# Experts of a small transformer: a unit's place products one unit later on TensorE, the rounding of sums one unit later on VectorE

**Trace summary.** How to read it: one execution, slowest core, us unless ns; L and a number is a source line. 1 busy time by engine, 2 the same in 40 slices (tenths; PEclk the granted TensorE clock), 3 DMA queues, 4 the chain that set the end, 5 groups by cost and what they waited for, 6 DMA issues and landing times. The chain is left out here.

```text
span 1282.8 us, 28258 instructions
## 1 busy us (share of the span) xinstructions
PE 954.0 (74%) x10886; PEld 744.1 (58%) x10886; DVE 984.6 (77%) x2194; ACT 674.2 (53%) x1281; POOL 754.2 (59%) x406
## 2 busy tenths in 40 slices
PE   3555221499996579999899999998999630299997
PEld 1221120398896236666666667666767530199996
DVE  5598778578886448888988888888888668578876
ACT  2786220143341357777777878777877440044342
POOL 0364200444430499999999999999999000254450
PEclk9898555599999579999999999999999855599999
DMA  8000020111110139999999999999999720011111
GB/s 310 1 0 1 1 70 0 28 31 32 28 28 2 49 69 180 178 176 175 170 181 181 174 163 175 177 173 173 176 175 169 125 71 0 18 34 47 33 49 34
DMA packets 319524, 123.72 MB, mean 96 GB/s; under 512 B 292640, under 2 KB 310048, under 8 KB 319136
## 3 DMA queue, kind: packets, MB, share of 16 engines
q1 hardware_dynamic: 315296, 112.99, 48.8%
q0 software_dynamic: 4096, 8.92, 3.0%
HBM read 18.84 MB, written 6.55 MB: 20 GB/s over the span
## 5 line engine op out<-in xcount | busy, mean ns | idle before, releaser
L906 POOL DMA_INDIRECT xg<-xn,idx x128 | 142.8, 1116 | 260.4 <-DVE y_lo L1028 115.0
L1254 PE MATMUL psO<-v_hi,pT_hi 128*128 128x128 f16 x1152 | 202.5, 220 | 17.5 <-DMA pT_lo<-p_lo 14.6
L1262 DVE TENSOR_REDUCE nmax<-psS 128x1 f32<-128x1024 f32 (+7 forms) x256 | 182.3, 748 | 27.4 <-PE psS L1205 27.4
L1254 PE MATMUL psO<-v_hi,pT_lo 128*128 128x128 f16 x1152 | 202.4, 220 | 0.0
L1254 PE MATMUL psO<-v_lo,pT_hi 128*128 128x128 f16 x1152 | 202.3, 220 | 0.0
L1307 ACT ACTIVATE psS<-psS,nmax 128x1024 f32<-128x1024 f32 (+7 forms) x256 | 184.2, 723 | 12.7 <-DVE nmax L1262 12.6
L1270 DVE TENSOR_TENSOR p_lo<-psS,p_hi 128x1024 f16<-128x1024 f32 x144 | 173.3, 1203 | 0.1
L1315 ACT ACTIVATE p_hi<-psS 128x1024 f16<-128x1024 f32 x144 | 147.2, 1022 | 4.9 <-DMA pT_lo<-p_lo 4.3
L1203 PE MATMUL psS<-qk_hi,qk_hi 128*128 128x512 f16 (+3 forms) x384 | 126.0, 328 | 31.1 <-POOL qk_lo L1481 20.2
L1472 POOL TENSOR_TENSOR turned<-straight,cos 128x1024 f32<-128x1024 f32 x48 | 113.0, 2354 | 54.9 <-ACT straight L1324 54.9
L1254 PEld LDWEIGHTS psO<-v_hi,pT_hi 128*128 128x128 f16 x1152 | 113.3, 98 | 33.2 <-DMA pT_lo<-p_lo 22.6
(11 more groups left out here) (230 smaller groups left out, 2885.9 us busy)
## 6 DMA issues: line engine op xcount, KB each, us to landing
swapped<-straight SPq DMA_DIRECT2D x96, 256.0 KB, 4.3
xn<-xs SPq DMA_DIRECT2D x8, 544.0 KB, 5.6
w_raw<-in_w SPq DMA_DIRECT2D x2, 2048.0 KB, 10.5
pT_lo<-p_lo SPq DMA_TRANSPOSE x144, 3.5
x<-in_x SPq DMA_DIRECT2D x4, 512.0 KB, 5.2
xg<-xn,idx POOLq DMA_INDIRECT x128, 2.7
pT_hi<-p_hi SPq DMA_TRANSPOSE x128, 3.7
out<-x SPq DMA_DIRECT2D x4, 512.0 KB, 3.2
```

The source lines that it names most:

```text
L906: pool.indirect_dma_start(xg[n % XB][:, c, :], None, xn_dram, bass.IndirectOffsetOnAxis(ap=idx[:, c, n:n + 1], axis=0)).then_inc(s_xg[n % ...
L1254: last = pe.matmul(psO[:, z * P:(z + 1) * P], p[:, at + i, :], v[r][:, i, cols], start=(i == 0 and m == 0), stop=(i == q and m == 2))
L1262: last = nc.vector.reduce_max(nmax[:, u, z:z + 1], bank_of(u)[:, columns(at, q)], AX_X, negate=True)
```

**Starting point.**

| what | us |
|---|---|
| median of 3 runs | 1289.44 (1282.68 to 1290.98) |
| the profiled execution's own time | 1284.61 |
| its span | 1282.8 |
| TensorE busy from 260 to 280 us, in the first expert stage | 20.00 of 20.00, granted clock 1.00 |
| VectorE busy in the same stretch | 15.55 of 20.00 |
| TensorE busy over the span | 954.0 |

**Computes.**

```python
probs = transpose(softmax(x @ gate_w), (0, 2, 1))        # x: 4 sequences x 1024 tokens x 128
g, m = top_k(probs, k)                                   # each of 8 experts takes k = 256 tokens
xin = vmap(lambda xb, mb: xb[mb])(x, m)
h = gelu(einsum('nekd,edf->nekf', xin, w1))              # 128 -> 512
h = einsum('nekf,efd->nekd', h, w2)                      # 512 -> 128
weighted = g[..., None] * h
out = zeros(...).at[flat_idx].add(weighted)              # rows go back to their tokens and are summed
return out.astype(bfloat16)
```

**Change tried.** On TensorE the place products of unit n-1 are issued after `down(n)`, `up(n + 2)` and `turn(n + 3)`, where those of unit n stood; the last unit's follow behind the loop. On VectorE `close` of a sequence moves from the end of its last unit's turn in the loop to the end of the next unit's turn, and for the last sequence behind the loop. No instruction, buffer or wait is added, taken away or changed in itself.

```diff
@@ TensorE
                     if n + LOOK + 1 < UNITS:
                         turn(n + LOOK + 1)
-                    back(n)
+                    if n:
+                        back(n - 1)
+                back(UNITS - 1)
@@ VectorE
                     if b and u == 2:
                         finish(b - 1)
-                    if u == E - 1:
-                        close(b)
+                    if b and u == 0:
+                        close(b - 1)
+                close(B - 1)
                 finish(B - 1)
```

**Outcome.** The kernel now needs 2.4% more time.

| | before | after |
|---|---|---|
| median us | 1288.39 (1282.68 to 1290.98, 4 runs) | 1318.95 (1316.13 to 1322.15, 4 runs) |
| span of the profiled execution, us | 1282.8 | 1314.3 |
| first expert stage, us | 167.4 | 182.4 |
| second expert stage, us | 162.4 | 179.6 |

The kernel before has one run more here than in the table ahead of the change. The kernel is slower: the ratio is 1.0244, with a 95% interval of 1.0202 to 1.0286. A stage is counted here from the start of its first transpose on TensorE to the start of its last rounding on VectorE (before: 240.4 to 407.8 and 1114.8 to 1277.2; after: 241.1 to 423.5 and 1129.1 to 1308.7). The two stages are 15.0 and 17.2 us longer, 32.2 us in sum, where the spans differ by 31.5: the loss lies in the expert stages.

The account below looks back on a forecast made before the run. The prediction took the experts, from 260 to 400 us and again from 1140 us, as bound by TensorE. New wait 40 us, 6 saved and about 2 for later rounding gave +36 on 1289.4: 1325 us, range 1306 to 1342.

Parts of the forecast that it names:

- The term of the new wait: Expert stages: TensorE idles some 0.75 us for xg_lo ahead of up, in 54 units of both stages, adding 40 us.
- The term of what is saved: Expert stages: part of TensorE's wait for y_lo ahead of the place products goes, 3 us a stage, 6 us in both.
- The term of the later rounding: Sequence starts in the expert stages: rounding a sequence's sums later adds about 2 us.
- The sum: Whole kernel: new wait 40 us, 6 us saved, about 2 us for later rounding, together +36 us on 1289.4.
- The way to the other side: VectorE finishes place(n+1) during TensorE's products ahead; only y_lo waits go, about 1280 us; within 1% had chance 0.08.

**Why the prediction was right.**

The prediction was 1325 us, in a range of 1306 to 1342, slower with a chance of 0.88. Measured were 1318.95 us against 1288.39, ratio 1.0244 (1.0202 to 1.0286).

**The main cause.** The change puts the place products of a unit behind the next unit's `down`, the `up` two units ahead of that one and a `turn` on TensorE, but leaves the work that refills their operand where it was: VectorE writes `place` of unit n+1 into the buffer that the products of unit n-1 read. VectorE therefore stood idle for 96.7 us ahead of `place`, with `hid_hi`, `xg_lo` and `hid_lo` behind it in its order, and TensorE, which before was busy without a break from 260 to 280 us, then waited for `xg_lo` ahead of `up`, 0.74 to 0.75 us in 53 of the 64 units. A unit came every 5.40 us in place of 4.67. Shown from two sides: with a third buffer for `place` and everything else as changed, the kernel took 1274.52 us; with two buffers, but `place` issued behind `hid_lo` on VectorE, it took 1273.95 us. With `xg_lo` moved ahead of `hid_hi`, the wait at `place` kept, the period fell by just that one instruction, from 5.40 to 4.80 us, and the time to 1291.61 us. So the cost goes by how late `xg_lo` comes after the products' end.

That VectorE takes its work in order is seen in one unit: ScalarE's GELU, the input of `hid_hi`, ended at 270.31 us and VectorE was idle then, yet `hid_hi` started at 272.09, behind the `place` that was let go at 271.29. The Trainium skill says in "PSUM — Partial Sum Buffer", section "Engine vs sequencer instructions", that VectorE's queue is a strict FIFO. The trace agrees.

TensorE's gap of 0.74 us came back unit after unit; a third buffer took it away (1274.52 us), and so did moving the refill behind the other work with the same two buffers (1273.95 us). In "Perfetto Trace Analysis", section "Optimization Strategy", the Trainium skill says that a gap which repeats on the engine that should be full can mean too little memory for the next tile, buffer counts among it. The run with the third buffer agrees.

**The term of the new wait** was forecast as 0.75 us in each of 54 units, 40 us: VectorE needs 1.85 us from the start of `place` to the end of `xg_lo` and 0.2 us to be let go, and for 1.3 us of that TensorE is busy with `down`. It held part by part. In the unit with the GELU above, `down` took over from the products at 271.09 us, `place` started 0.20 us later, `xg_lo` ended 1.82 us after that, and `down` kept TensorE for 1.33 us; 53 waits of 0.74 to 0.75 us were 39.5 us, and the whole wait for `xg_lo` rose by 41.5 us in both stages.

**The term of what is saved** was mis-sized: 3 us a stage, 6 in both, mostly in the last units, was forecast. The wait for `y_lo` fell from 18.4 to 6.8 us, 11.6 less. The last units gave what was forecast, 5.9 us. What the step took as staying were the waits behind `finish`, which adds a sequence's sums to `x` on VectorE, and it left out those behind `close`, which rounds them: the first fell by 3.5 us, the second, 2.3 us, went. In the changed kernel `y_lo` is wanted only by the next unit's `down`, a set of place products later, and these take about 1.8 us of TensorE's time. With a third buffer for `place`, the longest of the waits behind `finish` fell from 2.06 to some 0.27 us, by just that; in the changed kernel 1.27 us are left of it. The step also began from a list that ended at 400 us: the first stage's waits were 11.7 us and not 8.6, and the second's, taken as about as much, 6.7.

**The term of the later rounding**, about 2 us added, is of the right size for the three short new waits a stage ahead of the place products, 2.0 us in all. The list of the changed kernel calls them "issue"; with `xg_lo` moved ahead of `hid_hi`, six waits at the same places name the rounding. But against TensorE's new order alone the later rounding is a gain: with the rounding at its old place, six waits of 1.54 us for `y_lo` stand behind it, the wait for `y_lo` is 16.0 us and not 6.8, and the two stages are 4.6 us longer. So most of the 11.6 us saved hang on the later rounding. That kernel took 1321.16 us, so the later rounding was not what made the changed kernel slower.

**The sum** of +36 us was 5 us over the measured 30.6. The saving was taken 5.6 us too small and the new wait 1.5 us too small.

**The way to the other side**, that `place` gets done in time and the kernel ends at about 1280 us, 9 us under the kernel before, did not occur in the change as made, since the wait at `place` was there in nearly all units. The two kernels that took that condition away went there: 1274.52 and 1273.95 us, 11 us under the 1285.10 us of the kernel before in their runs.

**What to carry to other kernels.**

When a consumer is moved later in one engine's order, look for the instruction that refills its buffers, and ask what stands behind that one in its own engine's order: a later read is a later release, and the whole queue behind the refill waits with it. Either give the buffer one more copy, or move the refill behind the work that others need sooner; here both took a change that lost 2.4% to one that gained 0.8 to 0.9%. Size what an order can save wait by wait over the whole stage: for each, ask which late instruction it stands behind, and what will lie between that one and its reader in the new order.

**What the runs showed of the hardware.**

TensorE's granted clock did not react to the new gaps: in the stretches of 20 us from 260 to 420 us it stood at 1.00 throughout (the level of 2.4 GHz), with the 0.74 us stop in nearly every unit. In the kernel before, without these stops, it stood at 1.00 from 260 to 400 us. In these stretches none of the lost time comes from the clock.
